# A two-layer graph network on one core: the nodes' skip part computed inside the second edge layer, and the last stage left with the rest

## The chip, the cores and the metric

The kernel is one program on one core of a Trainium2 chip. The metric is device time in microseconds (us). Five engines with queues of their own work beside each other and meet at semaphores: TensorE (PE, with its weight loads as PEld), VectorE (DVE), ScalarE (ACT), GpSimd (POOL) and SyncE (SP), which here only issues transfers. Sixteen DMA engines move the data. PSUM is the memory that TensorE writes, SBUF the one that all engines share.

## The reference, cut to what matters

There are 50000 nodes with 128 features and 50000 edges (src, dst, a weight, 50 attributes), sorted by dst. All is float32.

```python
h = relu(layernorm(x))                               # no learned scale or shift
x = x + gcn(h, edges, edge_weight)                   # layer 1: weighted sums over edges, plus a self term
h = relu(layernorm(x))
w   = silu(edge_attr @ We1 + be1) @ We2 + be2        # layer 2: one filter row per edge
agg = segment_sum(h[src] * w, dst, 50000)
x = x + h + silu(agg @ Wn1 + bn1) @ Wn2 + bn2
```

Below, u stands for the part of the last line that does not depend on agg: x + h.

## The kernel before, in words

Nodes and edges are cut into 390 tiles of 128 rows, in 39 groups of ten (`K = 10`), and a tail of 80 rows. A pair is two tiles; a group has five pairs. The program runs in five stages, each a block of its own with one written order of work for each engine; no stage begins before all engines have left the one before.

1. Degrees: comparisons on DVE and ACT, counted by matmuls on PE.
2. Nodes, first time: a group's rows of x are loaded, normalised, and two tables are written to DRAM, `g_table` (what edge layer 1 gathers) and `z_table` (a scaled form of x, to which edge layer 1 adds its sums; column 128 of its 132 is the degree).
3. Edge layer 1 and
4. edge layer 2 (function `edge_layer`). POOL issues one indirect transfer per tile to gather rows (L657) and one per tile to add the tile's sums into a table (L683); an addition may start only when the pair before has landed (`sums_added`), since two pairs may add to the same row. Between gather and addition, in layer 2: DVE takes statistics of the gathered rows and computes the layernorm's coefficients (`norm`, a chain of small dependent instructions), ACT applies them (L813), PE makes the filters (`hide` L862, `make_filter` L870 and L874), DVE multiplies (`send`, L758), and PE sums equal destinations within a pair (L895 to L899) with a matrix of ones where two edges of the pair have the same dst. That matrix is made by a comparison on DVE (L721); a second one (L726) multiplies the comparison by a triangular mask `before` and counts in `dup` how many earlier edges of the pair have the same dst; a row with such an edge is sent to a spare row of the table (`pick_rows`), since its sum is already in the first one's. ACT copies the sums from PSUM (L833), and POOL adds them to `m_table`.
5. Nodes, second time: for every group, SP loads the rows of `z_table` and of `m_table`, DVE and POOL compute layernorm coefficients, ACT normalises (L205), PE transposes the sums (L1101), multiplies by Wn1 (L1108), adds bn2 through a small matmul (L1120) and multiplies by Wn2 (L1124), ACT applies silu (L1062) and copies the transposed sums (L1056), DVE adds (L1033, L1018), and SP stores `out` (L969).

What sets the order in layer 2: DVE's order for one group g is, for pairs k = 0 to 4, `send(g, k)`, then the comparison for pair k of group g+1, and after k = 2 the whole `norm(g+1)`, which waits for the ten gathers of group g+1. ACT's is, for each pair, `hide` (silu), the copy of the sums, and after k = 3 the normalisation of group g+1. SP loads the dst values spread over all partitions (L629) for a pair when enough earlier pairs are added and compared, then the edge attributes (L639). POOL's order is, for each pair, two gathers for the group after the next, a wait for the pair before to land, two additions. Stage 5's first loads of `z_table` (eight groups, ring `RING = 8`, L192) are issued by SP at the end of its layer-2 program, and its first statistics by DVE at the end of its own.

Of the kernel before, what the change touches and what calls it, by code (L numbers as in the profile page):

```python
# [16 lines left out]
ALU = mybir.AluOpType  # L17
ACT = mybir.ActivationFunctionType
F32 = mybir.dt.float32
# [4 lines left out]
N = 50000  # L24
# [12 lines left out]
ACT_TILES = 8  # L37
AHEAD = {1: 4, 2: 6}
# [6 lines left out]
assert ACT_TILES == K - 2 and RING % 2 == 0 and NG % 2 == 1 and 2 < NG % RING < RING  # L45
assert max(AHEAD.values()) <= RING - 2
# [26 lines left out]
def build(nc, x, src, dst, src_by_tile, dst_by_tile, attr_t, edge_weight, we1, be1, we2, be2, wn1, bn1, wn2, bn2, out):  # L73
    main = P * T
    with ExitStack() as ctx:
# [27 lines left out]
        b2e, b2n = sb("b2e", [3 * Q, D]), sb("b2n", [3 * Q, D])  # L103
        b2e_terms, b2n_terms = sb("b2e_terms", [3 * Q, 2 * D], BF16), sb("b2n_terms", [3 * Q, 2 * D], BF16)
# [160 lines left out]
        with ExitStack() as ph:  # L265
# [26 lines left out]
            def _(sp):  # L292
# [8 lines left out]
                for held, b in ((b2e, be2), (b2n, bn2)):  # L301
                    sp.dma_start(held[:, :], b.partition_broadcast(3 * Q)).then_inc(weights_in, 16)
# [13 lines left out]
            def _(pool):  # L316
# [14 lines left out]
                for at in (0, 2 * P):  # L331
                    nc.gpsimd.affine_select(out=before[:, at:at + P], in_=before[:, at:at + P], compare_op=ALU.is_gt,
                                            fill=0.0, base=0, pattern=[[-1, P]],
                                            channel_multiplier=1).then_inc(consts_set, 1)
# [3 lines left out]
                for b2, terms in ((b2e, b2e_terms), (b2n, b2n_terms)):  # L338
                    pool_steps.link(nc.gpsimd.tensor_copy(rest[:, :], b2[:, :]))
                    for quadrant in range(3):  # L340
                        pool_steps.link(nc.gpsimd.tensor_copy(terms[:, 0:D], rest[:, :]))
                        for at in range(quadrant + 1, 3):
                            later = slice(at * Q, (at + 1) * Q)
                            pool_steps.link(nc.gpsimd.tensor_copy(term[later, :], terms[later, 0:D]))
                            pool_steps.link(nc.gpsimd.tensor_tensor(rest[later, :], rest[later, :], term[later, :],
                                                                    ALU.subtract))
                    pool_steps.link(nc.gpsimd.tensor_copy(terms[:, D:2 * D], terms[:, 0:D]))
# [179 lines left out]
        def edge_layer(layer):  # L527
# [6 lines left out]
            with ExitStack() as ph:  # L534
# [15 lines left out]
                junk = buf("junk", [P, 2, 3 * P], BF16)  # L550
# [3 lines left out]
                pair_sums = [bank(f"pair_sums{b}") for b in range(2)]  # L554
# [609 lines left out]
```

## Time and profile before

| | |
|---|---|
| time, three runs | 3230.98, 3232.43 (median), 3233.04 us |
| profiled execution | span 3241.6 us, 36615 instructions; the page lists no other time of it |
| POOL busy | 2412.7 us, 74% |
| DVE busy | 1434.2 us, 44% |
| PE busy | 1292.9 us, 40% |
| ACT busy | 888.2 us, 27% |
| moved by DMA | 347.69 MB, mean 107 GB/s |
| transfers of a group of rows | 640 KB (660 KB for `z_table`) |

The span is the time from the first to the last instruction of one profiled execution. An engine's busy share is a mean over five stages with different limits, so it says little by itself: a stage is read from what its engines wait for. In the rows, a line of a timeline is start, duration, engine, line, operation, tiles, and in brackets the idle time just before with what ended it.

### The profile page before, as it was taken

What the parts mean: (1) busy time and instruction counts of PE and PEld (TensorE: products, weight loads), DVE (VectorE), ACT (ScalarE), POOL (GpSimd) and SP (SyncE); (2) the same over time, 40 slices, a digit from 0 to 9 for tenths busy, and PEclk for the clock granted to TensorE, in tenths of its full rate; (3) what the DMA queues carried; (4) which work ended last, traced back from release to release, by engine and by line L of the source; (5) the groups of instructions that cost most, each with busy time, mean ns of one, the idle gap of its engine ahead of it and who ended that gap; (6) DMA issues with size and microseconds to landing.
All of it is one profiled execution on the core that took longest, in us unless ns stands there. A gap on an engine that the chain in (4) does not pass through costs nothing. (4 is left out here: it accounts for less than half of the span.)

```text
span 3241.6 us, 36615 instructions
## 1 busy us (share of the span) xinstructions
PE 1292.9 (40%) x5867; PEld 1005.3 (31%) x5867; DVE 1434.2 (44%) x6645; ACT 888.2 (27%) x2208; POOL 2412.7 (74%) x2658
## 2 busy tenths in 40 slices
PE   5300222222222222222144545353645454554899
PEld 3200122222222222222123434242433343333777
DVE  9999412121212121212134444444444343436888
ACT  7677100000000000000012212122222222224999
POOL 2255688888888888888758888888888888865786
PEclk9755555555555555555555655556556555556999
DMA  2199544444444444444334444444444444445885
GB/s 78 34 395 387 165 83 80 83 80 83 80 83 82 82 82 81 83 81 83 39 70 66 72 65 72 66 71 67 71 67 68 69 70 68 68 111 155 275 284 190
DMA packets 270215, 347.69 MB, mean 107 GB/s; under 512 B 41332, under 2 KB 227672, under 8 KB 270168
## 3 DMA queue, kind: packets, MB, share of 16 engines
q0 software_dynamic: 137600, 104.17, 24.6%
q1 hardware_dynamic: 132568, 243.06, 23.5%
q14 instruction: 37, 0.30, 0.0%
q8 instruction: 10, 0.16, 0.0%
HBM read 191.72 MB, written 155.34 MB: 107 GB/s over the span
## 5 line engine op out<-in xcount | busy, mean ns | idle before, releaser
L683 POOL DMA_INDIRECT m_table<-sums,sums_at x391 | 629.7, 1610 | 151.5 <-issue 114.6
L683 POOL DMA_INDIRECT z_table<-sums,sums_at x391 | 633.3, 1620 | 141.2 <-issue 113.4
L833 ACT ACTIVATE sums<-pair_sums 128x256 f32<-128x256 f32 x392 | 149.7, 382 | 2052.9 <-PE pair_sums L899 1976.8
L895 PE MATMUL pair_sums<-got,same 128*128 128x128 f32 x392 | 154.6, 498 | 1151.1 <-DMA got<-g_table,gather_at 890.9
L657 POOL DMA_INDIRECT got<-z_table,gather_at x391 | 405.3, 1037 | 130.4 <-issue 110.6
L657 POOL DMA_INDIRECT got<-g_table,gather_at x391 | 389.0, 995 | 119.1 <-issue 119.1
L895 PEld LDWEIGHTS pair_sums<-got,same 128*128 128x128 f32 x392 | 98.3, 311 | 1207.2 <-issue 1127.0
L702 DVE COPY gather_at<-dst_i 128x10 int32 (+2 forms) x40 | 7.2, 183 | 900.1 <-DMA got<-g_table,gather_at 895.1
L895 PE MATMUL pair_sums<-message,same 128*128 128x128 f32 x392 | 120.3, 406 | 634.2 <-DVE message L758 634.2
L726 DVE SCALAR_TENSOR_TENSOR junk<-spread,key,before 128x128 bf16<-128x128 int32 (+2 forms) x782 | 321.2, 411 | 0.0
L895 PEld LDWEIGHTS pair_sums<-message,same 128*128 128x128 f32 x392 | 95.6, 300 | 642.9 <-issue 599.4
L862 PE MATMUL hidden_p<-ea,w1e 50*128 50x256 f32 x392 | 213.6, 642 | 48.8 <-DMA ea<-in_attr_t 48.8
L744 DVE TENSOR_SCALAR eps_d<-got 128x10 f32<-128x10 f32 (+1 forms) x40 | 9.0, 226 | 492.1 <-DMA got<-z_table,gather_at 492.1
L874 PE MATMUL filter_p<-w2e,hidden 128*128 128x128 f32 (+1 forms) x782 | 182.5, 379 | 0.8 <-ACT hidden L822 0.8
L198 DVE BATCH_NORM_STATS2 st_n<-rows_n 128x6 f32<-128x128 f32 (+1 forms) x782 | 169.2, 275 | 23.7 <-DMA rows_n<-z_table 23.6
L205 ACT ACTIVATE gt<-rows_n,coef_n 128x128 f32<-128x128 f32 x391 | 152.4, 479 | 63.6 <-POOL coef_n L142 63.6
L874 PEld LDWEIGHTS filter_p<-w2e,hidden 128*128 128x128 f32 (+1 forms) x782 | 162.5, 289 | 1.6 <-ACT hidden L822 1.6
L724 DVE TENSOR_SCALAR same<-spread,key,weight 128x128 f32<-128x128 int32 (+1 forms) x391 | 151.5, 389 | 25.9 <-DVE key L709 12.3
L813 ACT ACTIVATE normed<-got,coef 128x128 f32<-128x128 f32 x391 | 154.2, 481 | 21.7 <-DVE coef L142 21.7
L758 DVE TENSOR_TENSOR message<-normed,filter_p 128x256 f32<-128x256 f32 x196 | 81.9, 418 | 160.4 <-ACT normed L813 96.9
L205 ACT ACTIVATE on<-rows_n,coef_n 128x128 f32<-128x128 f32 x313 | 144.1, 507 | 15.3 <-DVE coef_n L142 15.2
L721 DVE TENSOR_SCALAR same<-spread,key 128x128 f32<-128x128 int32 (+1 forms) x391 | 131.8, 337 | 7.0 <-DMA spread<-in_dst_by_tile 7.0
(155 smaller groups left out, 3367.2 us busy)
## 6 DMA issues: line engine op xcount, KB each, us to landing
z_table<-zt SPq DMA_DIRECT2D x39, 660.0 KB, 8.6
rows_n<-z_table SPq DMA_DIRECT2D x39, 660.0 KB, 8.3
rows_n<-in_x SPq DMA_DIRECT2D x39, 640.0 KB, 6.6
g_table<-gt SPq DMA_DIRECT2D x39, 640.0 KB, 7.2
spread<-in_src_by_tile SPq DMA_DIRECT2D x195, 128.0 KB
m_table<-zeros SPq DMA_DIRECT2D x195, 128.0 KB
spread<-in_dst_by_tile SPq DMA_DIRECT2D x195, 128.0 KB
mn<-m_table SPq DMA_DIRECT2D x39, 640.0 KB, 6.6
```

The lines of the kernel that those rows point to most:

```text
L198: last = nc.vector.bn_stats(self.st[0:n, b * K + j, :], self.rows[0:n, b, j, 0:D])
L205: last = nc.scalar.activation(to[0:n, b, j, :], self.rows[0:n, b, j, 0:D], ACT.Relu, scale=self.coef[0:n, 0, at:at + 1], bias=self.coef[0: ...
L657: pool.indirect_dma_start(got[0:n, b, j, :], None, table[:, :], bass.IndirectOffsetOnAxis(gather_at[0:n, b, j:j + 1], axis=0)).then_inc(go ...
L683: pool.indirect_dma_start(sums_table[:, :], bass.IndirectOffsetOnAxis(sums_at[0:n, b, j:j + 1], axis=0), sums[0:n, b, j, :], None, compute ...
L721: nc.vector.tensor_scalar(same[0:n, b, k, at:at + others], theirs, mine, None, ALU.is_equal)
L724: nc.vector.tensor_scalar(same[0:n, b, k, at:at + others], theirs, mine, weight[0:n, b, j:j + 1], ALU.is_equal, ALU.mult)
L726: last = nc.vector.scalar_tensor_tensor(out=junk[0:n, (b + k) % 2, at:at + others], in0=theirs, scalar=mine, in1=before[0:n, at:at + other ...
L813: last = nc.scalar.activation(normed[0:n, b, j, :], got[0:n, b, j, 0:D], ACT.Relu, scale=coef[0:n, b, 0, j:j + 1], bias=coef[0:n, b, 1, j: ...
L833: nc.scalar.activation(sums[0:n, b, pair[0]:pair[-1] + 1, 0:D], pair_sums[(b + k) % 2][0:n, 0:len(pair) * D].rearrange("p (j d) -> p j d", ...
L862: nc.tensor.matmul(hidden_p[(b + k) % 2][:, 0:cols], w1e[:, :], ea[:, b, 2 * k * P:2 * k * P + cols], start=True, stop=True).then_inc(hid_ ...
L874: last = nc.tensor.matmul(bank_[0:n, m * D:(m + 1) * D], hidden[:, (b + k) % 2, m * n:(m + 1) * n], w2e[:, :], start=False, stop=(m == len ...
L895: last = nc.tensor.matmul(bank_[0:n, 0:D], same_[:, 0:n], data[0], start=True, stop=(len(pair) == 1))
```

## The change

Edge layer 2 and stage 5 divide the work on nodes differently.

- In edge layer 2 SP also loads, for each group, the rows of `z_table` by node order (`zr`). DVE takes their statistics (`node_stats`) and computes their layernorm coefficients together with those of the gathered rows (`norm` works on 20 columns instead of 10). ACT writes the normalised rows into three PSUM banks (`node_norm`), DVE adds the scaled rows to them (`skip_part`) into `un`, and SP stores that, which is u, over `g_table`; the last 16 groups (`DEEP = 16`) go to a buffer `uo` in SBUF instead.
- The sums of a pair are made transposed (messages as the weights, the comparison matrix as the moving side, two matmuls instead of three), copied by ACT, multiplied by Wn1 on PE, and copied again by ACT: what POOL adds into `m_table` has already been multiplied by Wn1. `pair_sums` and `hidden_p` have one bank instead of two.
- The comparison matrix of layer 2 is the one that also counts `dup`, so the first of the two comparisons is gone; the mask now includes the diagonal, and `pick_rows` tests for a count above 1. Layer 1 keeps both instructions.
- Stage 5 keeps: load of `m_table`, transpose, silu, Wn2, addition to u. It begins with the 16 groups whose u lies in SBUF and loads u for the others; bn2 is added by DVE to a whole group of u (`add_bias`). POOL has no work there.

The diff, cut to its core:

```diff
-                    nc.gpsimd.affine_select(... compare_op=ALU.is_gt,
+                    nc.gpsimd.affine_select(... compare_op=ALU.is_ge,
...
+                def keep_u(sp, g, b):
+                    if isinstance(g, int) and NG - DEEP <= g < NG:
+                        sp.dma_start(uo[:, g - (NG - DEEP), :, :], un[:, b, :, :]).then_inc(u_stored[b], 16)
+                    else:
+                        tiles, n = size(g)
+                        sp.dma_start(node_rows(g_table, g, tiles), un[0:n, b, 0:tiles, :]).then_inc(u_stored[b], 16)
...
                         if mlp:
+                            if not isinstance(g, int) or g >= 2:
+                                sp.wait_ge(u_ready, g)
+                                sp.sem_inc(waited, 1)
+                                keep_u(sp, g - 2, b)
+                            sp.dma_start(zr[0:n, b, 0:tiles, :], node_rows(z_table[0:N, :], g, tiles)
+                                         ).then_inc(rows_in[b], 16)
                             for k, pair in enumerate(pairs(tiles)):
...
-                                nc.vector.tensor_scalar(same[0:n, b, k, at:at + others], theirs, mine, None,
-                                                        ALU.is_equal)
+                                marks = same[0:n, b, k, at:at + others]
...
+                    def node_stats(g, i, b, tiles, n):
+                        dve.wait_ge(rows_in[b], i * 16 + 16)
+                        for j in range(tiles):
+                            nc.vector.bn_stats(st[0:n, tiles + j, :], zr[0:n, b, j, 0:D])
+                        nc.vector.tensor_copy(eps_d[0:n, tiles:2 * tiles], eps_d_all[0:n, bass.ds(g * K, tiles)])
+                        nc.vector.tensor_copy(r_now[0:n, b, 0:tiles], r_all[0:n, bass.ds(g * K, tiles)])
...
+                    def skip_part(g, i, b, tiles, n):
+                        dve.wait_ge(u_normed, g + 1)
+                        dve.wait_ge(u_stored[b], i * 16 + 16)
+                        for j in range(tiles):
+                            last = nc.vector.scalar_tensor_tensor(
+                                out=un[0:n, b, j, :], in0=zr[0:n, b, j, 0:D], scalar=r_now[0:n, b, j:j + 1],
+                                in1=un_p[j][0:n, :], op0=ALU.mult, op1=ALU.add)
+                        last.then_inc(u_ready, 1)
...
                                 compare(g + 1, 1 - b, k, nxt, nxt_n)
+                            if mlp and nxt and k == 0:
+                                node_stats(g + 1, i + b, 1 - b, nxt, nxt_n)
+                            if mlp and k == 1:
+                                skip_part(g, i, b, tiles, n)
                             if mlp and nxt and k == 2:
                                 norm(g + 1, i + b, 1 - b, nxt, nxt_n)
...
+                            if mlp:
+                                act.wait_ge(weighed, p + 1)
+                                nc.scalar.activation(
+                                    turned_sums[:, (b + k) % 2, 0:len(pair) * n],
+                                    pair_sums[(b + k) % 2][:, 0:len(pair) * n], ACT.Copy).then_inc(turned_ready, 1)
+                                act.wait_ge(weighed, p + 3)
+                            done = weighed_p if mlp else pair_sums[(b + k) % 2]
...
                                 norm(g + 1, 1 - b, *size(g + 1))
+                            if mlp and k == 4 and size(g + 1)[0]:
+                                node_norm(g + 1, 1 - b, *size(g + 1))
...
                                 if to := pair_ahead(g, i, b, k, 2):
                                     hide(*to)
+                                pe.wait_ge(message_ready, p + 3)
...
+                                if len(pair) == 2:
+                                    nc.tensor.matmul(bank_[:, 0:2 * P], data[1], same_[:, P:3 * P],
+                                                     start=True, stop=False, skip_group_check=True)
+                                nc.tensor.matmul(bank_[:, 0:n], data[0], same_[:, 0:n], start=(len(pair) == 1),
+                                                 stop=True, skip_group_check=True).then_inc(summed, 1)
                                 if to := pair_ahead(g, i, b, k, 1):
                                     make_filter(*to)
+                                pe.wait_ge(turned_ready, p + 3)
+                                pe.wait_ge(sums_ready, p + 2)
+                                for m in range(len(pair)):
+                                    last = nc.tensor.matmul(weighed_p[0:n, m * D:(m + 1) * D],
+                                                            turned_sums[:, (b + k) % 2, m * n:(m + 1) * n], w1n[:, :],
+                                                            start=True, stop=True)
+                                last.then_inc(weighed, 1)
...
+            turns = [*range(NG - DEEP, NG), *range(NG - DEEP), NG]
...
+                for c in range(NG + 1):
+                    tiles, n = size(c)
+                    sp.wait_ge(out_ready, c + 1)
+                    if c + RING <= NG:
+                        load(c + RING)
+                    sp.dma_start(node_rows(out, turns[c], tiles), uo[0:n, c % DEEP, 0:tiles, :]
+                                 ).then_inc(rows_out[c % DEEP], 16)
+                    before_, to = c - 2, c - 2 + DEEP
+                    if before_ >= 0 and to <= NG:
+                        tiles, n = size(to)
+                        sp.wait_ge(rows_out[to % DEEP], 16 * (before_ // DEEP + 1))
+                        sp.dma_start(uo[0:n, to % DEEP, 0:tiles, :], node_rows(g_table, turns[to], tiles)
+                                     ).then_inc(u_in[to % DEEP], 16)
...
+                def add_bias(c, i, b, tiles, n):
+                    dve.wait_ge(u_in[b], i * 16 + 16)
+                    here = uo[0:n, b, 0:tiles, :]
+                    nc.vector.tensor_tensor(here, here, b2n[0:n, :].unsqueeze(1).to_broadcast([n, tiles, D]),
+                                            ALU.add).then_inc(biased, 1)
```

## Rows read from the trace of the kernel before

**Rows 1.** Busy time by stretch: start:end, length, PE, PEld, DVE, ACT, POOL, clock, DMA
```profile
1635.00:2955.00 1320.00, 642.85 (x2542) 482.13 (x2542) 586.28 (x3049) 312.75 (x792) 1035.62 (x783) 0.56 0.42 71
2955.00:3241.60 286.60, 252.66 (x1761) 207.68 (x1761) 237.63 (x880) 253.22 (x697) 215.26 (x571) 0.98 0.77 253
```

**Rows 2.** Instruction groups of POOL, 1700 to 2840 us: busy, mean ns, idle before
```profile
L683 POOL DMA_INDIRECT m_table<-sums,sums_at x349 | 563.1, 1614 | 107.3 <-issue 103.8 <-ACT sums L833 3.5
L657 POOL DMA_INDIRECT got<-z_table,gather_at x349 | 363.8, 1042 | 106.3 <-issue 98.1 <-DMA m_table<-sums,sums_at 8.2
```

**Rows 3.** Timeline of POOL: a gather in mid-layer; an addition without gathers before it
```profile
2225.40 1.01 POOL L657 DMA_INDIRECT got<-z_table,gather_at  x1 [0.30 <-issue]
...
2945.63 1.55 POOL L683 DMA_INDIRECT m_table<-sums,sums_at  x1 [2.53 <-DMA m_table<-sums,sums_at]
```

**Rows 4.** Timeline of all engines over one group of edge layer 2
```profile
2203.99 0.42 DVE L758 TENSOR_TENSOR message<-normed,filter_p 128x256 f32<-128x256 f32 x1
...
2206.30 0.38 ACT L833 ACTIVATE sums<-pair_sums 128x256 f32<-128x256 f32 x1 [16.48 <-PE pair_sums L899]
2206.58 3.94 ACT L813 ACTIVATE normed<-got,coef 128x128 f32<-128x128 f32 x10
...
2207.53 1.06 PE L874 MATMUL filter_p<-w2e,hidden 128*128 128x128 f32 x4
...
2230.49 0.54 DVE L744 TENSOR_SCALAR eps_d<-got 128x10 f32<-128x10 f32 x1 [15.21 <-DMA got<-z_table,gather_at]
2230.57 2.02 DVE L746 BATCH_NORM_STATS2 st<-got 128x6 f32<-128x128 f32 x10
```

**Rows 5.** Instruction groups of the whole span
```profile
L744 DVE TENSOR_SCALAR eps_d<-got 128x10 f32<-128x10 f32 (+1 forms) x40 | 9.0, 226 | 492.1 <-DMA got<-z_table,gather_at 492.1
...
L1018 DVE SCALAR_TENSOR_TENSOR on<-rows_n,r_now,on 128x128 f32<-128x128 f32 x313 | 111.6, 396 | 0.0
```

**Rows 6.** SP and POOL timelines, and busy time by stretch, at the first stage-5 loads
```profile
2871.71 4.87 SPq L192 DMA_DIRECT2D rows_n<-z_table  x8
...
2879.62 0.99 POOL L657 DMA_INDIRECT got<-z_table,gather_at  x1 [0.30 <-issue]
2885.30 1.63 POOL L683 DMA_INDIRECT m_table<-sums,sums_at  x1 [4.69 <-DMA m_table<-sums,sums_at]
...
2874.00:2888.00 14.00, 2.08 (x7) 1.13 (x6) 2.38 (x14) 0.64 (x2) 7.79 (x7) 0.50 1.04 395
```

**Rows 7.** Busy time by stretch: inside stage 2, and inside stage 5
```profile
165.00:315.00 150.00, 0.00 (x0) 0.00 (x0) 146.48 (x659) 116.13 (x299) 85.09 (x344) 0.50 1.01 397
...
2980.00:3200.00 220.00, 200.52 (x1398) 163.45 (x1397) 196.31 (x744) 204.38 (x561) 175.42 (x468) 1.00 0.88 279
```

**Rows 8.** Timelines of PE, ACT and DVE over one pair of stage 5
```profile
3062.26 0.38 PE L1101 MATMUL mt_p<-ident,mn 128*128 128x128 f32 x2
3062.48 0.60 PE L1108 MATMUL hidden_p<-mt,w1n 128*128 128x256 f32 x2
...
3063.03 0.61 PE L1124 MATMUL out_p<-w2n,hidden 128*128 128x128 f32 x4
3063.47 0.38 PE L1101 MATMUL mt_p<-ident,mn 128*128 128x128 f32 x2
...
3063.11 0.47 ACT L1062 ACTIVATE hidden<-hidden_p,b1n 128x256 f32<-128x256 f32 x1
...
3063.14 0.40 DVE L1033 TENSOR_TENSOR on<-out_p,on 128x256 f32<-128x256 f32 x1
```

**Rows 9.** Timeline of SP: stage 5's first load
```profile
2960.39 0.33 SPq L955 DMA_DIRECT2D mn<-m_table  x1
```

**Rows 10.** Timeline of POOL: the start of edge layer 2
```profile
1673.35 0.95 POOL L657 DMA_INDIRECT got<-z_table,gather_at  x1 [11.61 <-ACT normed L813]
...
1676.50 1.64 POOL L683 DMA_INDIRECT m_table<-sums,sums_at  x1 [0.94 <-ACT sums L833]
```

**Rows 11.** The page's DMA issues: size and median time to landing
```profile
mn<-m_table SPq DMA_DIRECT2D x39, 640.0 KB, 6.6
```

More of the change, by code:

```diff
@@ L36 @@
 PACE = {1: 3, 2: 1}
-ACT_TILES = 8
-AHEAD = {1: 4, 2: 6}
+AHEAD = {1: 4}
+DEEP = 16
 ZW = 132
@@ L588, in pairs, with groups @@
                     return [range(j, min(j + 2, tiles)) for j in range(0, tiles, 2)]
-                def groups(eng, group, per_turn=None):
-                    with eng.Fori(0, NG // 2 - 1) as i:
+                def groups(eng, group, per_turn=None, first=0, last=NG // 2 - 1):
+                    for g in range(2 * first):
+                        group(g, g // 2, g % 2, K, P)
+                    with eng.Fori(first, last) as i:
                         if per_turn is not None:
@@ L816, in norm, with node_norm @@
                         last.then_inc(normed_ready, 1)
+                    def node_norm(g, b, tiles, n):
+                        act.wait_ge(u_ready, g + 1)
+                        for j in range(tiles):
+                            at = tiles + j
+                            last = nc.scalar.activation(
+                                un_p[j][0:n, :], zr[0:n, b, j, 0:D], ACT.Relu,
+                                scale=coef[0:n, b, 0, at:at + 1], bias=coef[0:n, b, 1, at:at + 1])
+                        last.then_inc(u_normed, 1)
                     def hide(p, g, i, b, k, pair, n):
@@ L964, in group @@
-                def group(g, i, b, tiles, n):
-                    sp.wait_ge(out_ready, g + 1)
-                    if to := node_group_ahead(g, i, b, RING):
-                        load(*to)
-                        nodes_2.load(sp, *to)
-                    sp.dma_start(node_rows(out, g, tiles), on[0:n, b, 0:tiles, :]).then_inc(rows_out[b], 16)
-                with sp.Fori(0, NG // RING - 1) as i:
-                    for b in range(RING):
-                        group(i * RING + b, i, b, K, P)
@@ new lines, in load @@
+                def load(c):
+                    tiles, n = size(c)
+                    sp.dma_start(mn[0:n, c % RING, 0:tiles, :], node_rows(m_table[0:N, :], turns[c], tiles)
+                                 ).then_inc(sums_in[c % RING], 16)
+                for c in range(RING):
+                    load(c)
+                for c in range(NG + 1):
+                    tiles, n = size(c)
+                    sp.wait_ge(out_ready, c + 1)
[9 more added lines that the diff above has]
+                                     ).then_inc(u_in[to % DEEP], 16)
@@ L1043, in group @@
-                    if tiles == 1:
-                        add_x1(0).then_inc(out_ready, 1)
-                stage_r(0, 0, 0, K, P)
-                node_groups(dve, group)
+                    dve.wait_ge(branch_added, c * PAIRS + (len(pairs(tiles)) + 2))
+                    dve.sem_inc(out_ready, 1)
+                dve.sem_inc(branch_added, 2)
+                for slot in range(DEEP):
+                    dve.sem_inc(u_in[slot], 16)
+                add_bias(0, 0, 0, K, P)
+                deep_groups(dve, group)
```

278 lines of the change are left out of this document (101 added, 177 removed).

## The prediction, made before the changed kernel was run

> **What bounds the kernel now.** Read the table of stretches first [rows 1]. Edge layer 2 takes 1320 us and stage 5 some 287; these two are all that the change rewrites. In layer 2 POOL is busy 1036 of 1320 us, every other engine under half. The groups of POOL's instructions say how full that is [rows 2]: an addition takes 1.614 us and a gather 1.042, and the idle time before them is nearly all "issue", a fixed gap of 0.30 us [rows 3]. Per group of ten tiles that is 10 x 2.656 + (107.3 + 106.3) / 34.9 = 32.7 us, and 39 groups make 1275 of the 1320 us. So POOL's issuing sets layer 2. The timeline shows the others waiting for it [rows 4]: DVE sat idle 15.2 us until gathers landed (492.1 us over 40 groups, 12.3 a group [rows 5]), and ACT 16.5 us.
>
> In stage 5 nothing stands out: of 220 us PE was busy 201, ACT 204, DVE 196, POOL 175, and the DMA engines 0.88 at 279 GB/s [rows 7]. All are nearly full, so the stage shrinks only if all of them get less, and that is what the change does.
>
> **Stage 5.** It runs from the first load at 2960.4 [rows 9] to 3241.6: 281 us. What is left in it, per group:
> - PE: the transposes of a pair reach the next matmul after 0.22 us and Wn2 the next after 0.44 [rows 8]; 5 x 0.66 = 3.3 us. The Wn1 product and the bn2 matmul are gone.
> - ACT: five silus of 0.47 us [rows 8], 2.4 us. The eight normalisations and five copies are gone.
> - DVE: five additions of 0.40 us [rows 8], 2.0 us, and the bn2 addition over 1280 columns, an estimate of at most another five times 0.40: 4.0 us. Statistics and L1018 are gone.
> - POOL: nothing.
> - DMA: 39 loads of sums, 39 stores and 23 loads of u (16 lie in SBUF). At 655,360 bytes each that is 101 x 0.655 = 66.2 MB, where three transfers for each group of 640 and 660 KB moved 77.5 MB.
>
> DVE's 39 x 4.0 = 156 us is the floor of the engines. For the DMA there are two rates. Stage 2 and the burst of eight loads moved 397 and 395 GB/s with the DMA engines at 1.0 [rows 6, 7]: 66.2 / 0.397 = 167 us. Stage 5 itself moved 279 [rows 7]: 237 us. SP now waits only for the store of two groups back, with six transfers queued behind it, so the queues should stay as full as in stage 2; I take the higher rate, and a tenth of the way to the lower. With a filling and a draining transfer of 6.6 us each [rows 11] the ends are 180 and 250 us, the value 187: **-94 us** (-101 to -31). So the bound moves from engines to the DMA.
>
> **The seam.** Today SP issues eight loads of 660 KB near the end of layer 2, and POOL's next addition starts 4.69 us after the gather, not 0.30 [rows 6]. Those loads are gone: **-4.4 us**. The statistics that DVE and ACT made there lay beside POOL's last additions and give nothing back.
>
> **Layer 2, the chain that must stay hidden.** DVE's waiting is the cover; what is added must fit in it. I count from the first message after the coefficients [rows 4]. Before: sums at +2.3, normalised at +6.5 (2206.58 + 3.94), DVE done at +11.3 (2230.49 - 15.21), then idle to +26.5; with 6.3 us of coefficients the chain is 17.6 of 32.7 us. Added, in order:
> - ahead of ACT's normalisation, the transposed copy (0.38, as the copy of the sums), the filter that PE now makes between (about 1.3 with its bias part, from 1.06 for its four) and the Wn1 product (four like it, 1.06): 2.7;
> - the next pair's copy, product and copy before `node_norm`: 1.8;
> - `node_norm`, ten like L813: 3.9;
> - silu, copy and product of the pair after it: 1.9;
> - PE then still has a hide, a sum and a filter before the third message: up to 4.3 in place of the 4.8 that stood behind the normalisation, so about 0; DVE's wider coefficients 0.3.
>
> Sum 10.6: the chain becomes about 28 of 32.7 us. DVE's own additions (ten statistics, 2.0 [rows 4]; ten sums in `skip_part`, 4.0 by 396 ns each [rows 5]; less ten comparisons) run while ACT makes `node_norm` and PE its products. POOL finds its sums later but still ahead of need: the pair 3 sums come at +5 after the message, and POOL asks for them three pairs into its group. So this costs 0 in mid-layer, with 4.5 us to spare; at the start of the layer nothing is ahead, and POOL waits for the first normalisation and the first sums (11.61 and 0.94 us today [rows 10]): `node_stats` 2.0, wider coefficients 0.3 and the extra copy and products 2.7 make **+5 us** (3 to 8, the latter with `node_norm` also in front of the first sums).
>
> **Layer 2, the transfers that POOL meets.** SP's in-order queue gains, per group, the store of u and the load of `zr`, 1.3 MB, 3.3 us at 397 GB/s [rows 7]. Behind them stand the attribute loads (needed a group later) and the next spread loads. An addition's landing has almost no slack: without gathers in front POOL waits 2.53 us for it [rows 3], and two gathers with their gaps cover 2 x 1.04 + 3 x 0.30 = 2.98 [rows 2, 3], so 0.4 us is spare. In the burst, one landing took 4.4 us longer [rows 6]: 2.5 us of work in about 7. Under full traffic an addition thus advances at 0.36 of its speed, and 3.3 us of burst can hold it by at most 3.3 x 0.64 - 0.4 = 1.7 us. SP reaches these transfers when DVE has compared pair 3 of the next group. My estimate is that their data flow from about 9 to 13 us into POOL's group: the message goes some 5 us in, then come the comparison, SP's two issues of 0.6 us (4.87 / 8 [rows 6]) and the queue's start. The second addition of POOL's pair 1 is issued until 12.6 (6.5 for pair 0, then two gathers and two additions with their gaps [rows 2]), so only the end of the burst meets its landing. I take 0.5 us a group: **+20 us** (0 to 1.7 x 39 = 66; at the 4.4 us of the burst, 171).
>
> The Trainium skill speaks against a small price here: its page "DMA: Bandwidth & Descriptors", section "Queues, rings and completion order", says that a DMA engine takes turns between queues packet by packet and that a completion count lands only after all earlier writes of that engine, across its queues. By that rule one addition a group waits out the burst's writes, which is rival 1 below.
>
> **POOL's own speed.** Where DVE idles a gather takes 1.01 us [rows 3], in the mean 1.042 [rows 2]: 0.03 x 391 = 12 us that some neighbour costs. The removed comparison may be it, or not; 0 taken, -12 at best. The Trainium skill ("SBUF - State Buffer", "Who interferes with whom") names it: a tensor_scalar in a two-port mode locks GpSimd out of the port that it writes descriptors through; by this the sum would be 12 us lower.
>
> Layer 1 keeps its instructions, and the bn2 preparation that leaves POOL's stage 1 stood beside DVE, so both give 0.
>
> **Sum.** -94 - 4.4 + 5 + 20 = -73 us. From the span of 3241.6 that is 3168; the median of the runs is 9.2 us (0.3%) under the profiled span, and with the same difference the time is **3159 us**.
>
> **Rivals.**
> 1. *Held additions* (the other side). In every group one addition is held as long as in the burst, 4.4 us: 171 instead of 20, -94 - 4 + 5 + 171 = +78, 3310 us. It decides from (94 + 4 - 5) / 39 = 2.4 us a group. For it: that one measured stall; against: the new burst is a quarter as long.
> 2. *The chain comes through.* If `zr` lands late or the products cost double, the chain passes 32.7 us; at 36.8, 4.1 x 39 = 160 and no held additions: +67, 3299 us. For it: PE, ACT and DVE now wait for each other twice a pair, with one bank each. Against: 4.5 us to spare.
> 3. *Stage 5 stays at 279 GB/s*: 250 us, -31 - 4 + 5 + 20 = -10, 3222 us. For it: a DMA share of 0.88 at that rate; against: the engines were full too.
> 4. *Additions unhindered and POOL relieved*: -94 - 4 + 5 - 12 = -105, 3127 us.
>
> **How the numbers follow.** Forecast 0.64, rival 1 0.08, rival 2 0.06, rival 3 0.12, rival 4 0.10. The forecast's own range is 3128 to 3215 (stage 5 half way to its low rate, or 66 us of held additions). With rivals 3 and 4 and the lower parts of 1 and 2 the range is 3118 to 3232. A difference under 0.2%, 6.5 us, can't be told from none. Faster: 0.62 + 0.09 + 0.10 and 0.05 from mild forms of 1 and 2 = 0.86; within 0.2%: 0.04, mostly rival 3; slower: 0.10.
>
> **What would show it.** Stage 5 near 187 us with DMA share about 1 and over 370 GB/s; if DVE or PE is full instead, that step is wrong. In layer 2 POOL's mean per group within 1 us of 32.7; its waits for `m_table` landings some 20 us more in total (rival 1: 170); DVE still waiting for `got` about 4 us a group (rival 2: none, and POOL waiting for `sums`). First addition 5 us later after the layer's start. A gather at 1.01 us would speak for rival 4. Layer 2 longer by 93 us or more would make the forecast wrong in sign.

## The result and the profile after

The changed kernel takes **3181.4 us** (median of four runs, 3174.7 to 3185.9) beside 3232.2 for the kernel before on the same chip: a ratio of **0.984 [0.983, 0.986]**, 51 us less. The forecast was 3159, the range 3118 to 3232.

Part of the kernel before's first profile was chance, so that kernel was profiled once more (the run `e11_before_again` below); its span is 3226.6 us instead of 3241.6. Against that second profile the stages compare as follows, read first in the table of stretches (start:end, length, busy time of PE, PEld, DVE, ACT and POOL, granted clock, DMA share, GB/s). The kernel before, second profile (the first profile's are [rows 1]):

```profile
1629.00:2942.00 1313.00, 658.22 (x2542) 494.11 (x2542) 587.39 (x3046) 312.94 (x792) 1033.76 (x783) 0.55 0.42 71
2942.00:3227.00 285.00, 255.24 (x1761) 208.23 (x1761) 241.07 (x880) 253.20 (x697) 215.05 (x571) 0.98 0.78 254
```

The changed kernel:

```profile
1628.00:2976.00 1348.00, 823.82 (x2934) 620.62 (x2934) 676.63 (x3391) 526.26 (x1371) 1019.15 (x783) 0.62 0.50 104
2976.00:3173.00 197.00, 155.73 (x1173) 134.79 (x1173) 134.64 (x236) 92.63 (x196) 0.00 (x0) 0.98 0.88 337
```

Edge layer 2 is 35 us longer (forecast +21), stage 5 is 88 us shorter (forecast -94), all before them is as it was.

**Layer 2 is still POOL's.** The 35 us can be read off POOL's two groups of instructions over the whole layer (busy, mean ns, idle before them). The kernel before, second profile:

```profile
L683 POOL DMA_INDIRECT m_table<-sums,sums_at x391 | 628.4, 1607 | 151.9 <-issue 110.4 <-DMA m_table<-sums,sums_at 29.9 <-ACT sums L833 9.0
L657 POOL DMA_INDIRECT got<-z_table,gather_at x391 | 404.8, 1035 | 120.4 <-issue 109.8 <-DMA m_table<-sums,sums_at 9.1 <-ACT normed L813 1.5
```

The changed kernel (for the first profile's middle see [rows 2]):

```profile
L712 POOL DMA_INDIRECT m_table<-sums,sums_at x391 | 627.4, 1605 | 199.8 <-issue 145.3 <-ACT sums L900 33.0 <-DMA m_table<-sums,sums_at 18.8
L686 POOL DMA_INDIRECT got<-z_table,gather_at x391 | 391.1, 1000 | 122.3 <-issue 118.7 <-ACT normed L864 3.3 <-DVE gather_at L732 0.3
```

Additions wait 199.8 - 151.9 = 47.9 us more; gathers take 404.8 - 391.1 = 13.7 us less and wait 1.9 more; the additions themselves 1.0 less. 47.9 - 13.7 + 1.9 - 1.0 = +35.1, the whole difference. So a loss of 48 and a gain of 14 lie on one engine.

The waits come once a group, behind the burst of transfers. In the changed kernel's timeline of POOL and SP:

```profile
2358.40 1.63 POOL L712 DMA_INDIRECT m_table<-sums,sums_at  x1 [2.00 <-issue]
...
2381.83 0.38 SPq L631 DMA_DIRECT2D g_table<-un  x1
2382.26 0.42 SPq L658 DMA_DIRECT2D zr<-z_table  x1
...
2391.30 1.62 POOL L712 DMA_INDIRECT m_table<-sums,sums_at  x1 [0.91 <-ACT sums L900]
```

and in its table of stretches, for the burst:

```profile
2383.00:2389.00 6.00, 3.34 (x18) 2.61 (x17) 2.19 (x11) 4.66 (x13) 5.09 (x4) 0.91 1.00 296
```

SP issues both transfers within a microsecond, the DMA engines are then full for 6 us, and POOL's addition starts 0.91 us after the gather in place of 0.30; a group earlier it was 2.00. "issue" stands for no releaser seen, and ACT's `sums` for the one that came last by the profile, but neither held POOL. In all 42 waits above 0.45 us between 1700 and 2840 us the copy of the sums had ended at least 7 us before POOL was free, and the last completion of the pair before, whose time the trace keeps too, came 1.00 to 1.02 us ahead of the addition. So these are waits for landings. Summed over the timeline between 1700 and 2840 us, waits above 0.30 are 47 us in the changed kernel and 0.4 and 0.8 in the two profiles of before.

**The chain stayed hidden.** DVE still waits for `got` in every group, 194.4 / 34 = 5.7 us (12.3 before [rows 5]), over 1700 to 2840 us:

```profile
L782 DVE TENSOR_SCALAR eps_d<-got 128x10 f32<-128x10 f32 x34 | 7.0, 205 | 194.4 <-DMA got<-z_table,gather_at 194.4
```

**Stage 5 goes at one pace from end to end**, 4.77 us a group, with the DMA engines full or not. The stretches of the changed kernel are one of the middle, where u is also loaded, and one near the end, where it isn't [rows 7]:

```profile
3016.00:3096.00 80.00, 64.89 (x500) 56.41 (x499) 57.37 (x101) 39.17 (x84) 0.00 (x0) 1.00 1.02 413
3146.00:3156.00 10.00, 8.56 (x65) 7.28 (x65) 7.34 (x13) 5.15 (x11) 0.00 (x0) 1.00 0.33 134
```

Its timelines of PE's matmuls into `out_p`, of DVE's work and of SP's stores, over one group [rows 8]:

```profile
3061.64 0.71 PE L1126 MATMUL out_p<-w2n,hidden 128*128 128x128 f32 x4 [1.35 <-DVE uo L1077]
3066.41 0.71 PE L1126 MATMUL out_p<-w2n,hidden 128*128 128x128 f32 x4 [0.85 <-DVE uo L1077]
...
3064.45 1.49 DVE L1067 TENSOR_TENSOR uo<-uo,b2n 128x1280 f32<-128x1280 f32 x1
3065.86 0.75 DVE L1077 TENSOR_TENSOR uo<-out_p,uo 128x256 f32<-128x256 f32 x2
3067.15 0.42 DVE L1077 TENSOR_TENSOR uo<-out_p,uo 128x256 f32<-128x256 f32 x1 [0.54 <-PE out_p L1126]
...
3064.76 0.43 SPq L1051 DMA_DIRECT2D out<-uo  x1
3069.53 0.48 SPq L1051 DMA_DIRECT2D out<-uo  x1
```

The bn2 addition for the next group holds DVE for 1.49 us. PE has filled both `out_p` banks by then, and stands until DVE reads one; afterwards DVE waits for PE. Neither is full (PE 64.9 of 80 us, DVE 57.4), but round trips between them make the pace, at a DMA share of 0.33 as at 1.02 (e3 and e4 below test this).

### The profile page after: what moved, and what is told of

It reads as the page before. It is cut to its first block and busy times, and to the rows that moved or that the text cites. A ratio compares the mean times of both kernels' runs of the same rounds, so it can differ in the third digit from the quotient of the medians.

```text
span 3172.9 us, 34619 instructions
## 1 busy us (share of the span) xinstructions
PE 1374.4 (43%) x5671; PEld 1069.7 (34%) x5671; DVE 1421.6 (45%) x6343; ACT 940.9 (30%) x2286; POOL 2171.8 (68%) x2076
## 5 line engine op out<-in xcount | busy, mean ns | idle before, releaser
L712 POOL DMA_INDIRECT m_table<-sums,sums_at x391 | 627.4, 1605 | 199.8 <-issue 145.3
L686 POOL DMA_INDIRECT got<-z_table,gather_at x391 | 391.1, 1000 | 122.3 <-issue 118.7
L900 ACT ACTIVATE sums<-pair_sums 128x256 f32<-128x256 f32 x196 | 75.0, 383 | 1172.1 <-PE pair_sums L981 1168.6
L959 PE MATMUL pair_sums<-same,message 128*128 128x256 f32 x390 | 208.5, 632 | 344.4 <-DVE message L806 344.4
L968 PE MATMUL weighed_p<-w1n,turned_sums 128*128 128x128 f32 (+1 forms) x782 | 201.1, 405 | 133.1 <-ACT turned_sums L894 133.1
L959 PEld LDWEIGHTS pair_sums<-same,message 128*128 128x128 f32 x390 | 85.7, 274 | 445.9 <-issue 406.6
L930 PE MATMUL hidden_p<-ea,w1e 50*128 50x256 f32 x392 | 200.6, 605 | 50.6 <-DMA ea<-in_attr_t 50.0
L968 PEld LDWEIGHTS weighed_p<-w1n,turned_sums 128*128 128x128 f32 (+1 forms) x782 | 167.7, 298 | 156.9 <-ACT turned_sums L894 154.2
L894 ACT ACTIVATE turned_sums<-pair_sums 128x256 f32<-128x256 f32 x196 | 73.7, 376 | 434.2 <-PE pair_sums L961 434.2
L756 DVE SCALAR_TENSOR_TENSOR junk<-spread,key,before 128x128 bf16<-128x128 int32 (+1 forms) x391 | 161.4, 413 | 0.0
L873 ACT ACTIVATE un_p<-zr,coef 128x128 f32<-128x128 f32 x391 | 152.8, 447 | 0.0
```

Source lines behind the costliest of these rows:

```text
L686: pool.indirect_dma_start(got[0:n, b, j, :], None, table[:, :], bass.IndirectOffsetOnAxis(gather_at[0:n, b, j:j + 1], axis=0)).then_inc(go ...
L712: pool.indirect_dma_start(sums_table[:, :], bass.IndirectOffsetOnAxis(sums_at[0:n, b, j:j + 1], axis=0), sums[0:n, b, j, :], None, compute ...
L756: last = nc.vector.scalar_tensor_tensor(out=marks, in0=theirs, scalar=mine, in1=before[0:n, at:at + others], op0=ALU.is_equal, op1=ALU.mul ...
L873: last = nc.scalar.activation(un_p[j][0:n, :], zr[0:n, b, j, 0:D], ACT.Relu, scale=coef[0:n, b, 0, at:at + 1], bias=coef[0:n, b, 1, at:at ...
L930: nc.tensor.matmul(hidden_p[:, 0:cols], w1e[:, :], ea[:, b, 2 * k * P:2 * k * P + cols], start=True, stop=True).then_inc(hid_summed, 1)
L959: nc.tensor.matmul(bank_[:, 0:2 * P], data[1], same_[:, P:3 * P], start=True, stop=False, skip_group_check=True)
```

## The experiments

Ratios are to the kernel before in the same runs. "Waits" are what POOL's additions wait above 0.30 us, summed over the waits above 0.45 in the timeline: from 1700 to 2340 us (SP's loop, groups 2 to 21), and from 2370 to 2840 us (the groups behind the loop; from 2447 us on u stays in SBUF).

| run | us | ratio, 95% | waits 1700-2340 | waits 2370-2840 |
|---|---|---|---|---|
| changed kernel | 3181.4 | 0.984 [0.983, 0.986] | 34.5 | 10.8 |
| e1_thin_transfers | 3159.4 | 0.978 [0.976, 0.980] | 14.3 | 15.4 |
| e2_compare_alone | 3221.7 | 0.997 [0.995, 0.998] | 3.1 | 1.7 |
| e3_no_bias | 3150.5 | 0.975 [0.973, 0.977] | 35.0 | 18.9 |
| e4_four_banks | 3150.3 | 0.975 [0.973, 0.976] | 36.6 | 18.0 |
| e5_spread_transfers | 3176.9 | 0.984 [0.983, 0.985] | 31.2 | 20.3 |
| e8_thin_sums | 3164.2 | 0.980 [0.979, 0.981] | 34.0 | 12.1 |
| e9_no_product | 3180.9 | 0.985 [0.984, 0.986] | 31.8 | 20.6 |
| e12_no_transfers | 3162.7 | 0.978 [0.977, 0.980] | 20.3 | 20.7 |
| e13_no_skip | 3143.7 | 0.972 [0.971, 0.974] | 7.1 | 14.6 |
| e14_four_direct | 3156.2 | 0.977 [0.975, 0.979] | 39.0 | 25.0 |
| e15_four_early_ea | 3175.2 | 0.978 [0.976, 0.980] | 41.7 | 29.3 |

The second column of waits moves between 11 and 21 us in kernels that are alike there, so differences of that size in it say nothing.

**e1_thin_transfers.** Theory: the burst of u and `zr` holds one addition a group. Rival: the longer chain of the engines does.

```
 keep_u, groups of the loop:
-    sp.dma_start(node_rows(g_table, g, tiles), un[0:n, b, 0:tiles, :])
+    sp.dma_start(rows(g_table)[:, bass.ds(g * K, 1), :], un[:, b, 0:1, :])
 and the same for zr: one tile of ten
```

> In edge layer 2, for the 21 groups of the loop (2 to 22) only the first of the ten tiles of a group is loaded into zr and stored from un (66 and 64 KB instead of 660 and 640); groups 0, 1 and 23 onwards move all. The rest of the work is as in the changed kernel. Theory 1, the additions are held by the transfers: POOL waits for a late landing once a group, 1.3 to 1.4 us over its 0.30 us gap, only in the groups that move all; in the loop no wait over 0.45 us, so layer 2 is about 21 x 1.35 = 28 us shorter than the changed kernel's 1348 us. Theory 2, the longer chain of DVE, ACT and PE makes POOL wait: the waits stay in all groups, and layer 2 stays within 6 us of 1348.

Measured: 22 us less than the changed kernel, waits in the loop 14.3 instead of 34.5. The transfers hold additions, but more than a third of the waits stays. The loop is 20 groups, 2 to 21, not the 21 of the expectation.

**e2_compare_alone.** Is the removed comparison what slowed the gathers?

```
 before.py, compare:
-    nc.vector.tensor_scalar(same[...], theirs, mine, ...)
-    nc.vector.scalar_tensor_tensor(out=junk[...], in0=theirs, scalar=mine, ...)
+    nc.vector.scalar_tensor_tensor(out=same[...], in0=theirs, scalar=mine, ...)
```

> The kernel before with one part of the change alone: one comparison per tile in edge layer 2 (mask with diagonal, count above 1), all else as before. Theory 1, the removed DVE comparison slowed POOL's issuing: the gathers of layer 2 take 1.00 us instead of 1.04 in the mean, 391 x 0.04 = 15 us, and the kernel is 10 to 18 us faster (0.3 to 0.6%). Theory 2, the shorter gathers of the changed kernel come from something else (other traffic, another run): gathers stay at 1.04 us, time within 5 us of before.

Measured: 0.9967 [0.9953, 0.9981], some 10 us less, and the gathers and additions of layer 2:

```profile
L657 POOL DMA_INDIRECT got<-z_table,gather_at x391 | 389.8, 997 | 119.5 <-issue 118.3 <-DMA m_table<-sums,sums_at 0.9 <-DVE gather_at L702 0.3
L683 POOL DMA_INDIRECT m_table<-sums,sums_at x391 | 628.2, 1607 | 158.1 <-issue 115.7 <-DMA m_table<-sums,sums_at 33.0 <-ACT sums L833 6.9
```

1035 ns became 997: 15 us over the layer, the changed kernel's gain to a microsecond. So the gathers' gain is the comparison's. Some 6 us of the 15 went to the additions, which wait 158.1 us over the layer, not 151.9, though no transfer was added; that fits faster gathers covering less of a landing. The prediction's remark on the Trainium skill ("SBUF — State Buffer", "Who interferes with whom") agrees: the instruction that went is a `tensor_scalar` on SBUF data. Which port mode it ran in, no run here shows.

**e3_no_bias and e4_four_banks.** Does DVE's bn2 addition hold PE, by way of the banks? One run drops the addition, the other gives PE two banks more.

```
 e3:
-    nc.vector.tensor_tensor(here, here, b2n..., ALU.add).then_inc(biased, 1)
+    dve.sem_inc(biased, 1)
 e4:
-    mt_p, out_p = banks("mt_p"), banks("out_p")
+    mt_p, out_p = banks("mt_p"), banks("out_p") + banks("out_q")
-    out_p[(b + k) % 2]
+    out_p[(b + k) % 4]
```

> The changed kernel without DVE's addition of bn2 in stage 5 (bn2 is left out of the result). Theory 1, stage 5 is paced by that addition, which stands in DVE's order ahead of the five additions that free PE's two banks: the period of a group falls from 4.77 us to 3.7 us (five pairs of 0.74 us on PE) wherever u is not loaded, and to the transfers' 4.7 us where three transfers a group move 1.97 MB at 413 GB/s; since the last 14 groups and the first two move less, stage 5 falls from 196 us to 165 to 180 us. Theory 2, as forecast, the DMA sets it: the period stays at 4.77 us and stage 5 at 190 us or more.

> The changed kernel with four PSUM banks for stage 5's products instead of two, so that PE can work on while DVE adds bn2; DVE's work is the same. Theory 1a, the pace comes from PE's waiting for a bank: as without the bn2 addition, period about 3.7 us at the end of the stage, stage 5 165 to 180 us. Theory 1b, DVE itself is the pace (1.49 + 5 additions): the period falls only to 1.49 + 5 x 0.42 = 3.6 to 4.2 us, stage 5 175 to 185 us. Theory 2, the DMA sets it: 4.77 us and 190 us or more.

Measured: both 31 us less than the changed kernel, and stage 5 is 165 us in each. The stretch of the whole stage in e4:

```profile
2989.00:3154.00 165.00, 150.03 (x1173) 136.16 (x1173) 128.65 (x236) 92.92 (x196) 0.00 (x0) 0.97 0.99 403
```

and in its timeline the first and the eighth of SP's stores, the ninth and the 26th:

```profile
2999.58 0.43 SPq L1051 DMA_DIRECT2D out<-uo  x1
...
3025.83 1.25 SPq L1051 DMA_DIRECT2D out<-uo  x1
3030.09 0.43 SPq L1051 DMA_DIRECT2D out<-uo  x1
...
3110.44 0.43 SPq L1051 DMA_DIRECT2D out<-uo  x1
```

The first seven intervals are 3.75 us in the mean, the 17 behind 4.73, as good as the changed kernel's 4.77; so of the 31 us some 7 come at the start and most of the rest after the last loads of u. The DMA share is 0.99: 66.2 MB at 403 GB/s are 164 us, the DMA's own floor. e3 has the same 403 with DVE busy 83 us instead of 129. Two edits with nothing in common but the loop between PE and DVE have one result, so that loop was the bound wherever u is not loaded; in the middle the DMA engines bind at nearly the same pace. e4 does all the work of the changed kernel and is the fastest such run.

**e5_spread_transfers.** The same bytes, but eight smaller transfers over the group.

```
 sync, for each pair k of the group:
+    if mlp and k >= 2: sp.dma_start(zr[:, b, first:first + many, :], ...)
...
+    keep_u(sp, g - 2, b, k)      # two tiles of u behind each ea load
```

> The changed kernel with the same bytes, but not in one burst: the 0.66 MB of zr come in three loads of 4, 4 and 2 tiles, each behind one of the group's spread loads, and the 0.64 MB of u go out in five stores of 2 tiles, each behind one of the ea loads. In the changed kernel POOL's additions wait 49.6 us over 0.30 us each between 1700 and 2900 us, and the run with transfers of one tile still shows some 30 us. Theory 1 (one addition a group waits for a landing behind the burst): the waits fall to 30 us or less, layer 2 is 20 to 40 us shorter, the time 3140 to 3165. Theory 2 (what is left in that run is the whole of it, and the chain of a pair makes the sums late): waits of 45 to 55 us, 3174 to 3186. Theory 3 (small transfers meet more additions): waits of 60 us or more, 3190 or more.

Measured: no difference (0.984), waits 31.2 and 20.3: theory 1's remedy fails. Smaller transfers hold more additions for less time each (between 2100 and 2320 us the timeline has twelve waits above 0.45 us, where the changed kernel has seven).

**e8_thin_sums, e9_no_product.** Does the skip part's arithmetic, or the Wn1 product in each pair's way, make sums late?

```
 e8, node_norm and skip_part:
-    for j in range(tiles):
+    for j in range(tiles if isinstance(g, int) else 1):
 e9, ACT's group:
-    (copy to turned_sums, wait for weighed)
-    done = weighed_p if mlp else pair_sums[(b + k) % 2]
+    done = pair_sums[(b + k) % 2]
```

> The changed kernel with all its transfers, but in the groups of the loop ACT normalizes and DVE sums only the first tile of ten of the skip part (a constant stands in the others): 9 ACT instructions of 0.4 us and 9 DVE instructions of 0.27 us less a group. Theory 1 (transfers hold the additions): waits of POOL's additions stay within 5 us of 49.6, the time is 3172 to 3186. Theory 2 (the skip part's arithmetic on ACT and DVE makes messages and sums late): waits fall to 30 us or less, layer 2 is 15 to 30 us shorter, the time 3150 to 3168.

> The changed kernel with the product by Wn1 left out of layer 2: ACT copies the pair's sums as they lie in PSUM, so an ACT copy of 0.38 us and two matmuls a pair go out of the way from message to addition. Theory 1 (transfers): waits within 5 us of 49.6, 3172 to 3186. Theory 4 (in more than half of the long waits the sums themselves come 0.5 to 1.0 us after POOL is free, since each pair passes PE and ACT twice): waits fall by 15 to 30 us, the time 3150 to 3168.

e8's edit reaches groups 0 to 35, the loops of DVE and ACT, so both columns of waits are without nine tenths of that arithmetic.

Measured: e9 0.985, waits unchanged: the product's two extra steps cost nothing in the middle of the layer. e8 is 17 us faster than the changed kernel, but its profile, of the slowest of its five runs (3173.3; the others 3163 to 3166), has the same waits, 46 us, and does not show where. Taken alone it is inconclusive.

**e11_before_again.** How much of the first profile was chance?

```
 no edit: before.py once more
```

> The kernel before, profiled once more. In the first profile layer 2 began at 1635.6 us and its first addition came 40.9 us later, with one idle stretch of DVE of 6.73 us ended by nothing that the profile shows. If both are this kernel's own, they are here again (1633 to 1637, 40 to 42 us). If they are chance, layer 2 begins at 1628 to 1631 as in the changed kernel's profiles, and the first addition comes 34 to 36 us later. Time 3226 to 3236 either way, or up to 3242.

Measured: 3228.4 us. POOL's first gather and first addition of layer 2, in this profile:

```profile
1629.89 1.04 POOL L657 DMA_INDIRECT got<-z_table,gather_at  x1 [0.31 <-issue]
...
1659.50 1.64 POOL L683 DMA_INDIRECT m_table<-sums,sums_at  x1 [0.95 <-ACT sums L833]
```

and in the changed kernel:

```profile
1629.23 1.04 POOL L686 DMA_INDIRECT got<-z_table,gather_at  x1 [0.47 <-issue]
...
1663.68 1.63 POOL L712 DMA_INDIRECT m_table<-sums,sums_at  x1 [4.06 <-ACT sums L900]
```

29.6 us against 34.5. In the first profile it was 40.0, from this gather to the addition of [rows 10]:

```profile
1636.55 1.05 POOL L657 DMA_INDIRECT got<-z_table,gather_at  x1 [0.31 <-issue]
```

There a gather waited 11.61 us for ACT's first normalisation [rows 10], in the second profile 1.46; 6.7 us of DVE idle lie between, which no record of this core ends; they, and a start of layer 2 some 7 us later, are not in the second execution, so I take them for chance. Against the first profile the change seemed to gain 5.5 us here; against the second it costs 4.8.

**e12_no_transfers, e13_no_skip.** What are the waits that e1 left?

```
 e12, groups of the loop:
-    sp.dma_start(... u and zr ...)
+    sp.sem_inc(u_stored[b], 16); sp.sem_inc(rows_in[b], 16)
 e13: e12 and the edit of e8
```

> The changed kernel without the store of u and the load of zr in groups 2 to 21 (zr of these is whatever the buffer held; the arithmetic is all done). Between 1700 and 2340 us, some 19 groups, POOL's additions wait 34.5 us over 0.30 each in the changed kernel and 14.3 with transfers of one tile (0.13 MB a group instead of 1.3). Theory 1 (any bytes of these transfers delay a landing that has a few tenths to spare): the waits there fall to 5 us or less, layer 2 is 25 to 35 us shorter than in the changed kernel, the time 3145 to 3160. Theory 2 (the rest comes from messages and sums that ACT, DVE and PE finish late): 10 to 15 us stay, 3156 to 3166.

> As the run without transfers in groups 2 to 21, and ACT and DVE do only the first tile of ten of the skip part in the groups of the loop. Theory 1: no different from the run without transfers, waits of 5 us or less between 1700 and 2340. Theory 2: 10 us less of waits than that run has, and 10 us less time. What is left of waits then is not the skip part's.

Measured: e12 is e1 again (0.978), 20.3 us of waits, of which 4.5 is one wait behind the first full transfers at 2337 us: 15.7. Two come in every second group. e13 is 19 us faster still and has 4.1 (7.1 less 3.0 behind the first full transfers). So without transfers the skip part's ACT and DVE work still costs POOL some 12 us here, against my step that it costs nothing. It does so by landings too: in both runs the sums had been there for 6 us or more at every wait. e12's SP and POOL at such a place, in the timeline:

```profile
1853.71 13.68 SPq L651 DMA_DIRECT2D spread<-in_dst_by_tile  x5
...
1858.89 1.62 POOL L718 DMA_INDIRECT m_table<-sums,sums_at  x1 [1.43 <-issue]
```

and the stretch ahead of the addition:

```profile
1856.00:1858.00 2.00, 2.00 (x4) 1.25 (x5) 0.36 (x2) 0.86 (x2) 1.15 (x2) 0.50 0.94 189
```

ACT had written the sums for it 13 us before; the DMA engines are at 0.94 for two microseconds ahead, where POOL's own transfers and SP's first key loads of the group meet. This tells all waits of e12's loop apart: within 1.6 us of the end of the addition before, SP's transfers, there keys and attributes but for the last wait, take 0.29 to 0.53 of the DMA engines' time at the 21 waits, and at most 0.26 at the 76 pairs that start on time. In the changed kernel SP gets to them late, since its `ea` loads wait for hidden parts that PE now makes later:

```profile
2114.31 15.01 SPq L664 DMA_DIRECT2D ea<-in_attr_t  x5
2130.10 16.47 SPq L648 DMA_DIRECT2D spread<-in_dst_by_tile  x5
```

In the kernel before these two rows took 8.8 and 22.8 us at the same place.

**e14_four_direct.** With e4's four banks, and in the last 16 groups the copy of u goes; DVE writes u in place.

```
 skip_part, groups kept in SBUF:
-    out=un[0:n, b, j, :]
+    out=uo[:, g - (NG - DEEP), j, :]
 keep_u: the dma_start of these groups is a sem_inc; DVE's loop ends where SP's does
```

> The changed kernel with four out_p banks in stage 5 (3150.3 alone), and in the last 16 groups DVE writes u where stage 5 reads it, so the copy of 0.64 MB a group goes; DVE's loop is unrolled for these groups. Theory 1 (transfers hold the additions): the 10.8 us of waits between 2370 and 2840 halve, layer 2 is 4 to 8 us shorter, the time 3140 to 3148. Theory 2: the same 10 us, 3148 to 3156. Unrolled code could cost more than it gives: 3156 or above.

Measured: 0.977 [0.975, 0.979] against 0.975 for e4, so nothing gained, and waits of 25.0 us, of which four single ones of 3.5 to 3.7. Theory 1's number failed; theory 2 and a price of the unrolled code can't be told apart at 3156.2. These four waits end 1.00 us behind a landing like the others; what held these landings so long is not shown.

**e15_four_early_ea.** If SP's lateness bunches the key loads, an earlier SP should free the additions.

```
 sync (with e4's banks):
-    sp.wait_ge(hid_summed, g * PAIRS + (k + 1))
+    sp.wait_ge(hid_summed, g * PAIRS + (k - 1))      # not under 1
```

> The changed kernel with four out_p banks (3150.3 alone, 36.6 us of waits over 0.30 between 1700 and 2340), and SP's five ea loads wait for the hidden part of two pairs earlier, so that SP is free sooner. In the kernel before SP spends some 8.5 us a group on the ea loads and 23 on the spread loads; in the changed kernel 14 to 16 and 14 to 18, since the pairs of PE and ACT come later; the spread loads then follow one another closely and meet an addition. Theory 1 (that is the second part of the waits, the 15.7 us that stay without transfers): the spread loads are spaced over 20 us or more again, 10 to 12 us of the waits go, and 15 to 25 us over the whole layer; 3125 to 3140. Theory 2 (the ea loads' bytes come into the burst of u and zr instead): waits stay or grow, 3146 to 3165.

Measured: 0.978 (3175.2, where the kernel before took 3243.7), waits 41.7 and 29.3. SP did get free, and its rows show what came instead:

```profile
2119.59 3.87 SPq L664 DMA_DIRECT2D ea<-in_attr_t  x5
2124.25 29.10 SPq L648 DMA_DIRECT2D spread<-in_dst_by_tile  x5
```

The key loads are spaced over 29 us, but the five `ea` loads fall within 4 us behind the burst: theory 2. So the bunching of key loads as the cause of the rest is argued from e12's rows and not shown. e9's rows limit it further:

```profile
2112.23 9.98 SPq L664 DMA_DIRECT2D ea<-in_attr_t  x5
2123.00 21.19 SPq L648 DMA_DIRECT2D spread<-in_dst_by_tile  x5
```

There the key loads are spaced nearly as in the kernel before, and the waits in the loop stay at 31.8 us: with u and `zr` in place, spacing the key loads gives nothing back.

## Why the prediction was right, step by step

- **Stage 5, -94: measured -88, near by luck: two errors nearly cancel.** The step that failed is "So the bound moves from engines to the DMA". I had taken each engine's busy sum and compared the largest, 4.0 us a group, with the DMA; the pace of 4.77 is no engine's sum but a round trip through two banks. The bn2 addition was sized at 2.0 and took 1.49; what it does to PE was not in the sum at all. The sign that the prediction named did not come either: over the whole stage the DMA share is 0.88 at 337 GB/s, not about 1 and over 370. In the middle the DMA engines are full as well (1.02 at 413 GB/s), so there the step held and the loop cost little; at the start and after the last u loads it costs the 31 us that e3 and e4 give back. The other error: the DMA's term of 187 us was 22 too high. At 403 GB/s over the whole stage, filling and draining included, it is 165. Rival 3's 279 GB/s was not seen.
- **Held additions, +20: place right, size over twice too small.** The whole rise of the additions' waits is 47.9 us, of which some 47 lies between 1700 and 2840: 1.4 us a group. I had 3.3 us of burst meeting a landing by its end; the DMA engines are full for 6, and the addition two pairs in does wait. About half goes with the transfers (34.5 to 15.7 in the loop, e12), most of the rest with the skip part's arithmetic (to 4.1, e13); how that arithmetic makes landings late stays open, and with the transfers in place e8's profile kept its waits without it, so the two parts don't simply add. My bounds of 0 to 66 held it; rival 1's 4.4 us a group did not come. The slack was also smaller than 0.4: where nothing is held, the landing comes 1.74 us after the end of the addition before (median between 1700 and 2840), POOL starts 1.00 us behind a landing at the earliest there, and the faster gathers cover only 2 x 1.00 + 3 x 0.30 = 2.90. That leaves 0.16 us. The rule on completion counts that the prediction named ("DMA: Bandwidth & Descriptors", "Queues, rings and completion order", of the Trainium skill) gives the direction; e12's waits, at a DMA share of 0.94 without any u or `zr`, show that u and `zr` are not needed for it.
- **POOL's own speed, 0 taken: measured -13.7**, beyond the best of -12, and the comparison's alone (e2). Rival 4 had this half right.
- **Start of the layer, +5: +4.8.** First addition after 34.5 us, not 29.6; it waits 4.06 us for `sums`, where it waited 0.95. Some 1.8 of that is the extra copy and product (e9, without them, waits 2.29). Of the rest of the 4.8, 1.7 lies ahead of the end of ACT's first normalisation, and some 1.4 is `node_norm`, which stands in front of the first sums here, as the prediction had only in its upper bound:

```profile
1652.62 3.95 ACT L864 ACTIVATE normed<-got,coef 128x128 f32<-128x128 f32 x10 [11.27 <-DVE coef L142]
1656.48 3.91 ACT L873 ACTIVATE un_p<-zr,coef 128x128 f32<-128x128 f32 x10
1660.68 0.37 ACT L894 ACTIVATE turned_sums<-pair_sums 128x256 f32<-128x256 f32 x1
```

- **The seam, -4.4: -3.9.** The wait of 4.58 us at the first stage-5 loads of the second profile (4.69 in [rows 6]) is gone; the same addition, the first of the 185th pair, waits 0.68:

```profile
2901.03 1.62 POOL L712 DMA_INDIRECT m_table<-sums,sums_at  x1 [0.68 <-issue]
```

- **The chain, 0 in mid-layer: right as to the chain**, with 5.7 us to spare a group where I had 4.5; e9 takes the product out and gains nothing. Wrong in that only time on the chain was counted: the same work moves SP's waits, and with them DMA traffic.
- **The sum.** -88 + 47.9 - 13.7 + 1.9 - 1.0 = -53, the difference of the two profiles (3226.6 and 3172.9) but for 1 us; the medians differ by 51. The forecast's own range does not follow from what is named for it: no held additions with a stage of 180 us give 3132, 66 us of them 3205, and stage 5 half way to its low rate some 3190, not 3128 and 3215; the measured 3181 lies inside either way. Of the 22 us between 3159 and 3181, layer 2 has 14 (28 more of waits than forecast, start and seam within them, less 14 of gathers) and stage 5 has 6.

## What to carry to other kernels

Where two engines hand results over through a few buffers, walk one round trip with the longest single instruction in it; the largest busy sum is only a floor, and here two more PSUM banks were worth 31 us. When work is moved beside a DMA-bound or DMA-waiting engine, count the slack of each completion (here 0.16 us in 2.90) before the engines' time: spreading the transfers did not help, only fewer of them did. Profile the kernel before twice: two executions differed by 10 us in the start of one layer, twice the effect that was forecast there.

## What the runs showed of the hardware

- One DVE instruction a tile, of 0.31 or 0.37 us in the mean by its size, made POOL's 391 indirect gathers 38 ns slower in the mean (1035 where it ran, 997 without).
- The DMA engines of one core moved 403 GB/s over a whole stage of loads and stores, and 413 in its middle.
- With no gathers in front, at the end of layer 2, POOL's next addition starts 2.5 to 2.7 us after the one before has ended: the completion comes 1.6 to 1.8 us after that end, and POOL starts 0.9 behind it. Beside key loads of 128 KB one landing kept POOL 1.1 us longer than its gathers cover (e12).
